# Projecting the second attention's keys and first queries inside the expert loop

## The chip, the cores and the metric

The kernel runs on one core of one Trainium2 chip. What is measured is the time of one execution on the device in microseconds (us); lower is better. Engines are named as in the profile: PE is TensorE, ACT is ScalarE, DVE is VectorE, POOL is GpSimd, SP is the queue that starts transfers. Each engine works through its own instructions in program order, and semaphores tie the engines together.

## The reference

Two layers act on 2048 tokens of 128 features. Layer 0: layer norm, an attention of 8 heads over 2048 context rows, and a mixture of 16 experts (4 chosen for each token) with a shared expert. Layer 1: layer norm, an attention of 16 heads of 8 features within each of 32 batches of 64 tokens, then an MLP and a feed-forward with ternary weights. The change concerns the border between the experts and the second attention:

```
x = x + ffn(layernorm(x))                     # experts: c = gate weights, a = silu(x w1) * (x w3), y = (a c) w2
q = layernorm(x) @ Wq + bq;  k = ctx @ Wk + bk;  v = ctx @ Wv + bv      # by 16 heads of 8
scores = q k^T / sqrt(8);  attn = softmax(scores);  out = attn v
```

The keys come from the context alone; the queries need the normalised x of their own token chunk.

## The kernel before

Tokens are worked in four chunks of 512. A matmul with high precision is three matmuls (`mm3`): high part by high part, high by low, low by high; the high part is a copy rounded to fp32r, the low part the rest. PSUM has eight banks of 512 columns.

The expert loop has U = 36 units, nine for each chunk (eight hold two experts each, the ninth the shared one). In step u TensorE computes the two hidden products of unit u (`hidden`, banks 0 to 3), spreads the gate weights (`coefs`, banks 4 and 5, not for the ninth), and multiplies unit u-2 by w2 (`moe_y`), which adds up in bank 6 for even and bank 7 for odd chunks. ScalarE does Silu of unit u, then the high part act_hi of unit u-1; VectorE multiplies (`moe_act`), GpSimd makes act_lo (VectorE for some units). The bank of 6 and 7 that no chunk adds up in is free for work between units: projections of values (`values_rows`, at the units in V_AT), the turn of gate weights (`coefs_turn`, at COEF_LAST), the turn back of a finished chunk (`turn_back`), which VectorE adds to x (`add_back`, one unit later), followed by statistics and centring for the next layer norm. These places in the order are written out by hand as unit numbers.

Behind the loop come the last chunk's turn back, add-back, statistics and centring, the key projections of four chunks in full fp32 (line 1556), the turns of all normalised chunks (line 1559), the first queries, and the masking of keys by head (VectorE for chunk 0, line 1136, GpSimd for the rest, line 522). Keys are stored four times, each copy with all but some heads set to zero; queries twice, by parity.

The second attention has NU = 16 units of two batches. In step u TensorE computes the scores of unit u (`scores1`, line 1580, two pairs of banks in turn), then turns the probabilities of unit u-3 (`probs_turn`, banks 4 and 5) and multiplies them by the values (`values1`, line 1595), which waits for ScalarE's copies. VectorE takes row maxima and subtracts (`soft1`, lines 1143 and 1146), and sums unit u-1 (`sums1`, line 1150). GpSimd divides. ScalarE has exp (`exp1`, line 735) and copies the turned probabilities out of PSUM (`turn_out`). Its order before, in step u:

```
for v in values_units(u):
    turn_out(v)
if u < NU and u != U1_LAG:
    exp1(u)
```

with U1_LAG = 3. In step 3 alone the queries of chunks 1 to 3 are written first, then exp, then the copies of units 0 and 1; step 4 has no copies.

Of the kernel before, what the change touches and what calls it, by code (L numbers as in the profile page):

```python
# [13 lines left out]
def two_layer_xattn_ffn(nc: bass.Bass, t, out):  # L14
# [39 lines left out]
    with stack:  # L54
# [118 lines left out]
        sb("attention_operands", [P, 2 * W])  # L173
        sb("attention_operands_too", [P, 2 * W - 64])
# [4 lines left out]
        kT1 = sb("kT1", [P, B, HP, M])  # L179

        qT1 = sb("qT1", [P, B, 2, M])


        UW = 4 * GU * 2 * M
        p1_own = sb("p1", [P, 2 * UW])
        p1 = [a.rearrange("p (e b g k) -> p e b g k", e=2, b=2, g=GU) for a in (
# [35 lines left out]
        kT_done, kT_copied, k0_masked, k_masked, v_done, v_copied = sems("kv1", "k k_copied k0_masked k_masked v v_copied")  # L222
# [37 lines left out]
        def values_units(u):  # L260

            return [0, 1] if u == U1_LAG else [u - U1_LAG] if u > U1_LAG + 1 else []
# [5 lines left out]
        def q1_bank(n):  # L268


            return n if n == 0 else 4 + n
# [4 lines left out]
        LN2_LAST, COEF_MORE, GATES_LAST, COEF_LAST = 4, 7, 6, 19  # L276
        V_AT = (2, 3, 8, 9, 10, 15, 16, 17)
# [37 lines left out]
        def values_bank(r):  # L315

            return 7 if V_AT[r] < FT + 2 else 6

# [19 lines left out]
        def ln_bank(k, n):  # L338

            if k == 2:  # L340
                return MX_BANK if n == 2 else Q_BANK
            return Q_BANK if k == 1 and n >= 2 else LN_BANK[k] + n
# [33 lines left out]
        def _(pool):  # L376
# [142 lines left out]
            def mask_keys(n, j):  # L519

                pool.wait_ge(kT_copied, n + 1)
                pool.tensor_scalar(batches(kT1, n)[:, :, j, :], act_f[:, n].rearrange("p (b m) -> p b m", m=M),
                                   mask_pair[:, j:j + 1], None, ALU.mult).then_inc(k_masked, 1)

# [26 lines left out]
        def _(act):  # L551
# [129 lines left out]

            def moe_high(u):
# [9 lines left out]
            for u in range(U + 4):  # L692
# [18 lines left out]
            load_function(ACT.Exp)  # L711
            def k1_out(n):

                act.wait_ge(kT_done, n + 1)
                copy(act_f[:, n], ps[:, n, :]).then_inc(kT_copied, 1)

            k1_out(0)
            k1_out(1)
            for n in range(NC):
                ln_high(3, n)  # L720
            def q1_out(n):
                act.wait_ge(q1_done, n + 1)
                for r in range(2):
                    last = nc.scalar.activation(batches(qT1, n)[:, :, r, :], by_batch(q1_bank(n)), ACT.Identity,
                                                scale=mask2[:, r:r + 1], bias=bq_odd[:, r:r + 1])
                last.then_inc(q1_copied, 1)

            q1_out(0)
            k1_out(2)
            k1_out(3)  # L730

# [95 lines left out]
        def _(dve):  # L827
# [307 lines left out]
            for j in range(HP):  # L1135
                nc.vector.tensor_scalar(batches(kT1, 0)[:, :, j, :], act_f[:, 0].rearrange("p (b m) -> p b m", m=M),
                                        mask_pair[:, j:j + 1], None, ALU.mult).then_inc(k0_masked, 1)

# [99 lines left out]
        def _(pe):  # L1238
# [130 lines left out]
            def moe_y(u):  # L1369
# [151 lines left out]

            for u in range(U + 2):
# [15 lines left out]
                if u in V_AT:  # L1538
# [217 lines left out]
```

## Time and profile before

| what | value |
| --- | --- |
| median of 3 runs | 1207.85 us (1207.14 to 1209.04) |
| profiled execution | 1208.53 us, span 1206.8 us |
| PE busy | 1131.4 us (94%) |
| DVE busy | 869.5 us (72%) |
| ACT busy | 684.4 us (57%) |
| POOL busy | 325.7 us (27%) |
| chain that ended last | PE 81%, DVE 13%, ACT 2%, issue 2% |

The span is the time from the first to the last instruction in the trace; the rest of the execution's time lies around it. Times inside the trace are counted from the span's start. The first attention takes the first 940 us or so and is the same in both kernels; the expert loop ends near 1055 us, the second attention near 1137 us. A busy TensorE is not one at its peak, as the ends of its matmuls are modelled and overlap.

### The profile page before, as it was taken

The page shows a single profiled execution, that of the slowest core. Times are in us where ns is not written, and L with a number is a line of the kernel's source. Part 1 is how long each engine was busy: PE and PEld are TensorE (multiplying, and loading weights), DVE is VectorE, ACT ScalarE, POOL GpSimd, SP SyncE. Part 2 cuts the span into 40 slices and gives each one's busy share as a digit, 9 for nine tenths or more (in the row PEclk, how much of TensorE's full clock was granted, in tenths as well). Part 3 has the DMA queues.
Part 4 walks back from the last instruction along what each step waited for, and adds up shares of the span by engine and source line. Part 5 has one row for each costly group of instructions (what it writes and reads, how often), then busy time and mean ns, then how long its engine had stood idle before and what let it go on. Part 6 is the DMA issues. An engine that isn't in the chain of part 4 may idle for free.

```text
span 1206.8 us, 16034 instructions
## 1 busy us (share of the span) xinstructions
PE 1131.4 (94%) x5356; PEld 842.3 (70%) x5356; DVE 869.5 (72%) x1546; ACT 684.4 (57%) x844; POOL 325.7 (27%) x226
## 2 busy tenths in 40 slices
PE   5899999999999999999999999999999989967767
PEld 3667777777777777777777777777777667644546
DVE  5777777666677777777766667777777766778878
ACT  3555565566656555565556655556556555455655
POOL 5532221332211111111111221112111234465531
PEclk9899999999999999999999999999999999979878
DMA  6000000000000000000000000000000000000001
GB/s 169 20 21 20 3 9 2 1 1 0 0 0 0 0 0 0 0 0 0 0 0 0 0 0 0 0 0 1 1 1 1 1 1 1 1 1 2 1 1 35
DMA packets 8974, 8.75 MB, mean 7 GB/s; under 512 B 3011, under 2 KB 7686, under 8 KB 8838
## 3 DMA queue, kind: packets, MB, share of 16 engines
q1 hardware_dynamic: 4758, 6.40, 1.7%
q10 hardware_dynamic: 4176, 1.84, 0.6%
q8 instruction: 23, 0.38, 0.1%
q14 instruction: 17, 0.14, 0.0%
HBM read 7.19 MB, written 1.05 MB: 7 GB/s over the span
## 4 chain that ended last, share of the span: by engine, by line
PE 81%; DVE 13%; ACT 2%; issue 2%; DMA 1%; POOL 0%; DVEq 0%; ACTq 0%
PE ps L1243 21%; PE ps L1245 21%; PE ps L1244 21%; PE ps L1271 10%; PE ps L1513 2%; DVE max_part L897 2%; DVE p_lo L912 2%; DVE x_centred L858 1%; DVE gmax L1143 1%; PE ps L1250 1%; DVE tile_stats L839 1%; DMA ctxT<-in_ctxT_dram 1%; DVE gsum L1150 1%; PE ps L1277 1%; ACT x_centred L553 1%
## 5 line engine op out<-in xcount | busy, mean ns | idle before, releaser
L592 ACT ACTIVATE p_hi<-ps 128x1024 fp32r<-128x1024 f32 x256 | 262.8, 1026 | 366.8 <-PE ps L1245 366.8
L897 DVE TENSOR_REDUCE max_part<-ps 128x1 f32<-128x512 f32 x512 | 337.0, 685 | 86.0 <-PE ps L1271 85.9
L471 POOL TENSOR_TENSOR p_lo<-p_full,p_hi 128x1024 fp32r<-128x1024 f32 x64 | 152.1, 2397 | 686.7 <-ACT p_full L598 686.7
L598 ACT ACTIVATE p_full<-ps 128x1024 f32<-128x1024 f32 x256 | 261.0, 1019 | 0.0
L912 DVE TENSOR_TENSOR p_lo<-p_full,p_hi 128x1024 fp32r<-128x1024 f32 x192 | 240.4, 1252 | 1.0
L1271 PE MATMUL ps<-ctxT_hi,q_hi 96*128 96x512 f32 x512 | 206.7, 413 | 9.7 <-DVE max_part L897 9.2
L1243 PE MATMUL ps<-q_hi,ctxT_hi 100*128 100x512 f32 x512 | 206.4, 403 | 0.9 <-DVE q_hi L907 0.9
L1243 PE MATMUL ps<-p_hi,ctx_hi 128*97 128x512 f32 x512 | 204.9, 400 | 0.6 <-DVE p_lo L912 0.6
L1245 PE MATMUL ps<-q_hi,ctxT_lo 100*128 100x512 f32 x512 | 202.7, 396 | 0.0
L1244 PE MATMUL ps<-q_lo,ctxT_hi 100*128 100x512 f32 x512 | 202.3, 395 | 0.0
L1245 PE MATMUL ps<-p_hi,ctx_lo 128*97 128x512 f32 x512 | 201.9, 394 | 0.0
L1244 PE MATMUL ps<-p_lo,ctx_hi 128*97 128x512 f32 x512 | 201.8, 394 | 0.0
L1271 PEld LDWEIGHTS ps<-ctxT_hi,q_hi 96*128 96x128 f32 x512 | 97.1, 190 | 55.4 <-DVE max_part L897 31.5
L918 DVE RECIPROCAL recip_den<-ps 128x4 f32<-128x4 f32 x32 | 5.9, 183 | 166.2 <-PE ps L1513 166.2
L1243 PEld LDWEIGHTS ps<-q_hi,ctxT_hi 100*128 100x128 f32 x512 | 97.4, 190 | 23.6 <-DVE q_hi L907 1.2
L1244 PEld LDWEIGHTS ps<-q_lo,ctxT_hi 100*128 100x128 f32 x512 | 97.8, 191 | 21.2
L1245 PEld LDWEIGHTS ps<-q_hi,ctxT_lo 100*128 100x128 f32 x512 | 96.5, 189 | 22.3
L1243 PEld LDWEIGHTS ps<-p_hi,ctx_hi 128*97 128x97 f32 x512 | 83.7, 163 | 39.6 <-DVE p_lo L912 9.0
L1245 PEld LDWEIGHTS ps<-p_hi,ctx_lo 128*97 128x97 f32 x512 | 83.2, 163 | 35.3
L1244 PEld LDWEIGHTS ps<-p_lo,ctx_hi 128*97 128x97 f32 x512 | 84.2, 164 | 30.9
L515 POOL TENSOR_TENSOR act_lo<-act_full,act_hi 128x512 fp32r<-128x512 f32 x31 | 40.0, 1291 | 79.7 <-ACT act_hi L553 79.7
L642 ACT ACTIVATE act_gate<-ps 128x512 f32<-128x512 f32 x36 | 21.5, 597 | 47.4 <-PE ps L1245 47.3
(247 smaller groups left out, 1271.7 us busy)
## 6 DMA issues: line engine op xcount, KB each, us to landing
weight_stage<-in_w_dram SPq DMA_DIRECT2D x3, 576.0 KB, 3.4
x_tok<-in_x_dram ACTq DMA_DIRECT2D x4, 256.0 KB, 6.1
out_dram<-x_tok SPq DMA_DIRECT2D x4, 256.0 KB, 2.3
ctx_k<-in_ctx_dram ACTq DMA_DIRECT2D x1, 768.0 KB, 15.0
ctxT<-in_ctxT_dram SPq DMA_DIRECT2D x1, 768.0 KB, 9.4
wq0T<-in_wq_dram SPq DMA_DIRECT2D x1, 512.0 KB, 3.8
wo<-in_wo_dram SPq DMA_DIRECT2D x1, 512.0 KB, 11.2
wk0T<-in_wk_dram SPq DMA_DIRECT2D x1, 384.0 KB, 5.1
```

What stands on the lines that cost most here:

```text
L471: pool.tensor_tensor(p_lo[:, j % 4, :], p_f[:, j % 2, :], f32(p_hi[:, j % 4, :]), ALU.subtract).then_inc(pl_pool_done, 1)
L515: pool.tensor_tensor(act_lo[:, u % 4, :], act_f[:, u % 4, :], f32(act_hi[:, u % 4, :]), ALU.subtract).then_inc(alo_pool_done, 1)
L592: nc.scalar.activation(p_hi[:, j % 4, :], src, ACT.Exp, scale=SCORE0).then_inc(ph_done, 1)
L598: nc.scalar.activation(p_f[:, j % 2, :], src, ACT.Exp, scale=SCORE0).then_inc(pf_done, 1)
L642: nc.scalar.activation(act_g[:, u % 2, :], ps[:, u % 2, :], ACT.Silu).then_inc(gate_done, 1)
L897: nc.vector.reduce_max(mx_part[:, k // NC, k % NC:k % NC + 1], ps[:, max_bank(k, first), :], axis=AX).then_inc(mx_read, 1)
L912: nc.vector.tensor_tensor(p_lo[:, j % 4, :], p_f[:, j % 2, :], f32(p_hi[:, j % 4, :]), ALU.subtract).then_inc(pl_done, 1)
L1243: mm(o, l_hi, r_hi, start=start, stop=False)
L1244: mm(o, l_hi, r_lo, start=False, stop=False)
L1245: return mm(o, l_lo, r_hi, start=False, stop=stop)
L1271: mm(ps[:, max_bank(k, first), :], q_hi[0:C, i % 2, qt * P:(qt + 1) * P], ctxT_hi[0:C, kc * W:(kc + 1) * W], start=True, stop=True).then_i ...
L1513: last = mm(y_out[:, k, 0:D + 1], o_sb[:, k * P:(k + 1) * P], b_h, start=True, stop=True)
```

## The change

Keys are projected inside the expert loop, at units 16, 24, 32 and 34, and masked by ScalarE straight from PSUM, in two halves of two activations in the two units behind. The turns of chunks 0 to 2 for the third layer norm come at units 18, 27 and 36, the queries of chunks 0 and 1 at units 21 and 30. All of these use the free one of banks 6 and 7, with waits that keep them apart; some value projections and the last turn of gate weights move to other units. The last chunk's turn back, add-back, statistics, centring and queries, and the queries of chunk 2, lie between the attention's first units. The attention's ScalarE order changes, and unit 1 has its copies in step 4. GpSimd's and VectorE's masking go. Two tensors change places in memory.

```
         def values_units(u):
-            return [0, 1] if u == U1_LAG else [u - U1_LAG] if u > U1_LAG + 1 else []
+            return [u - U1_LAG] if u >= U1_LAG else []
         def q1_bank(n):
-            return n if n == 0 else 4 + n
+            return 7 if n == 0 else 6
-        LN2_LAST, COEF_MORE, GATES_LAST, COEF_LAST = 4, 7, 6, 19
-        V_AT = (2, 3, 8, 9, 10, 15, 16, 17)
+        LN2_LAST, COEF_MORE, GATES_LAST, COEF_LAST = 4, 7, 6, 14
+        V_AT = (2, 3, 8, 9, 10, 12, 15, 23)
+        K_AT = (16, 24, 32, 34)
+        LN3_TURN = (18, 27, 36)
+        Q1_AT = (21, 30)
+        K_BANK = (6, 7, 6, 6)
...
# GpSimd
-            pool.wait_ge(masks_done, 1)
-            for j in range(HP):
-                mask_keys(1, j)
             for u in range(NU):
-                if u < 2 * HP:
-                    mask_keys(2 + u // HP, u % HP)
...
# ScalarE
+            def k1_out(n, part):
+                act.wait_ge(kT_done, n + 1)
+                if n + part == 0:
+                    act.wait_ge(masks_done, 1)
+                for j in range(part * HP // 2, (part + 1) * HP // 2):
+                    nc.scalar.activation(batches(kT1, n)[:, :, j, :], by_batch(K_BANK[n]), ACT.Copy,
+                                         scale=mask_pair[:, j:j + 1]).then_inc(k_masked, 1)
...
+                for n in range(NC):
+                    if u in (K_AT[n] + 1, K_AT[n] + 2):
+                        k1_out(n, u - K_AT[n] - 1)
+                if u - 1 in LN3_TURN:
+                    ln_high(3, LN3_TURN.index(u - 1))
+                if u - 1 in Q1_AT:
+                    q1_out(Q1_AT.index(u - 1))
...
                 if 1 <= u <= U:
                     moe_high(u - 1)
+                if u == U + 1:
+                    load_function(ACT.Exp)
...
             for u in range(NU + U1_LAG):
                 if u > U1_LAG + 1 and (u - U1_LAG) % 2 == 0:
                     pick_even((u - U1_LAG - 2) // 2)
+                if u == U1_LAG - 1:
+                    q1_out(2)
                 if u == U1_LAG:
-                    for n in range(1, NC):
-                        q1_out(n)
+                    ln_high(3, 3)
+                if u < NU:
                     exp1(u)
+                if u == U1_LAG:
+                    q1_out(3)
                 for v in values_units(u):
                     turn_out(v)
-                if u < NU and u != U1_LAG:
-                    exp1(u)
...
# VectorE
-            add_back(0, NC - 1, 6 + (NC - 1) % 2)
-            ln_scale(3, NC - 1)
-            for n in range(NC):
-                ln_low(3, n)
...
+                if u - 1 in LN3_TURN[0:2]:
+                    ln_low(3, LN3_TURN.index(u - 1))
+            ln_low(3, 2)
...
             for u in range(NU + U1_LAG):
+                if u == U1_LAG - 1:
+                    ln_scale(3, 3)
+                if u == U1_LAG:
+                    ln_low(3, 3)
                 if u < NU:
                     soft1(u)
+                if u == 0:
+                    add_back(0, NC - 1, 6 + (NC - 1) % 2)
...
# TensorE
                 if u == 2 * FT:
                     pe.wait_ge(cT_copied, NC)
+                    pe.wait_ge(v_copied, 7)
+                    pe.wait_ge(ln_lo, 2 * NC + 1)
+                if u == 3 * FT:
+                    pe.wait_ge(ln_lo, 2 * NC + 2)
...
                     if u == V_AT[5]:
-                        pe.wait_ge(x_ready, 1)
+                        pe.wait_ge(Y_copied, 1)
+                    if u == V_AT[6]:
+                        pe.wait_ge(cT_copied, NC)
+                    if u == V_AT[7]:
+                        pe.wait_ge(x_ready, 2)
                     values_rows(V_AT.index(u))
                 if u == COEF_LAST:
-                    pe.wait_ge(v_copied, 8)
+                    pe.wait_ge(x_ready, 1)
                     coefs_turn(3)
+                if u in K_AT:
+                    n = K_AT.index(u)
+                    pe.wait_ge(*((v_copied, 7), (v_copied, 8), (x_ready, 3), (k_masked, 3 * HP))[n])
+                    mm(ps[:, K_BANK[n], :], wk1[:], chunk(ctxT[0:C + 1, :], n), start=True, stop=True).then_inc(kT_done, 1)
+                if u in LN3_TURN:
+                    n = LN3_TURN.index(u)
+                    pe.wait_ge(k_masked, (1, 2, 4)[n] * HP)
+                    ln_turn(3, n)
+                if u in Q1_AT:
+                    n = Q1_AT.index(u)
+                    pe.wait_ge(Y_copied, n + 2)
+                    project1(n)
                 if u >= LN3_AT - 1 and (u - LN3_AT + 1) % FT == 0 and u < U:
+                    pe.wait_ge(*((v_copied, 6), (q1_copied, 1), (q1_copied, 2))[(u - LN3_AT + 1) // FT])
                     turn_back(Y_copied, (u - LN3_AT + 1) // FT, 6 + (u - LN3_AT + 1) // FT % 2)
-            turn_back(Y_copied, NC - 1, 6 + (NC - 1) % 2)
-            for n in range(NC):
-                mm(ps[:, n, :], wk1[:], chunk(ctxT[0:C + 1, :], n), start=True, stop=True).then_inc(kT_done, 1)
-            for n in range(NC):
-                ln_turn(3, n)
...
-                pe.wait_ge(*((sub_done, u - 1) if u >= 2 else (kT_copied, 2 * u + 2)))
+                pe.wait_ge(*((sub_done, u - 1) if u >= 2 else (a_done if u else gate_done, U)))
...
             for u in range(NU + U1_LAG):
                 if u < NU:
                     scores1(u)
+                if u == 1:
+                    turn_back(Y_copied, NC - 1, 6 + (NC - 1) % 2)
+                    project1(2)
+                if u == U1_LAG - 1:
+                    pe.wait_ge(x_ready, NC)
+                    ln_turn(3, 3)
                 if u == U1_LAG:
-                    for n in range(1, NC):
-                        project1(n)
+                    pe.wait_ge(q1_copied, 3)
+                    project1(3)
                     pe.wait_ge(q1_copied, NC)
```

## Rows read from the trace of the kernel before

**Rows 1.** TensorE's timeline, expert loop: start, us, engine, line, operation, out<-in, count
```profile
996.66 0.40 PE L1243 MATMUL ps<-xT_hi,expert_weights 128*128 128x512 f32 x1
...
1044.57 0.40 PE L1243 MATMUL ps<-xT_hi,expert_weights 128*128 128x512 f32 x1
...
1048.49 0.40 PE L1243 MATMUL ps<-act_hi,expert_weights 128*128 128x512 f32 x1
...
1049.19 0.40 PE L1243 MATMUL ps<-xT_hi,expert_weights 128*128 128x512 f32 x1
...
1055.95 3.60 PE L1556 MATMUL ps<-ctxT,wk 97*128 97x512 f32 x8
```

**Rows 2.** Timelines of ScalarE and GpSimd, unit 33; in brackets idle time before, and releaser
```profile
1045.46 0.60 ACT L642 ACTIVATE act_gate<-ps 128x512 f32<-128x512 f32 x1 [1.20 <-PE ps L1245]
1045.96 0.62 ACT L553 ACTIVATE act_hi<-act_full 128x512 fp32r<-128x512 f32 x1
...
1046.66 1.30 POOL L515 TENSOR_TENSOR act_lo<-act_full,act_hi 128x512 fp32r<-128x512 f32 x1 [1.01 <-ACT act_hi L553]
```

**Rows 3.** The chain that ended last, in order of time: start, us, what
```profile
1041.98 0.44 PE ps L1250 x4
...
1066.42 2.10 PE ps L1580 x8
...
1078.26 4.02 ACT qT L724 x6
```

**Rows 4.** VectorE's timeline, second attention
```profile
1068.55 1.23 DVE L1143 TENSOR_REDUCE gmax<-ps 128x16 f32<-128x1024 f32 x1 [2.18 <-PE ps L1580]
...
1079.69 1.22 DVE L1146 TENSOR_TENSOR spare<-ps,gmax 128x1024 f32<-128x1024 f32 x1
...
1088.92 1.23 DVE L1143 TENSOR_REDUCE gmax<-ps 128x16 f32<-128x1024 f32 x1 [6.58 <-PE ps L1580]
1090.18 1.23 DVE L1146 TENSOR_TENSOR weight_stage<-ps,gmax 128x1024 f32<-128x1024 f32 x1
...
1133.47 1.23 DVE L1146 TENSOR_TENSOR spare<-ps,gmax 128x1024 f32<-128x1024 f32 x1
```

**Rows 5.** VectorE's timeline, expert loop and the gap behind it
```profile
997.77 0.68 DVE L1091 TENSOR_TENSOR x_tok<-x_tok,ps 128x512 f32<-128x512 f32 x1
...
1045.21 0.68 DVE L1091 TENSOR_TENSOR x_tok<-x_tok,ps 128x512 f32<-128x512 f32 x1
...
1052.04 1.11 DVE L858 TENSOR_SCALAR x_centred<-x_tok,mean_var,row_scale 128x128 f32<-128x128 f32 x4
...
1056.15 0.69 DVE L1091 TENSOR_TENSOR x_tok<-x_tok,ps 128x512 f32<-128x512 f32 x1 [2.40 <-PE ps L1250]
...
1058.19 0.17 DVE L844 TENSOR_SCALAR row_var<-mean_var 128x4 f32<-128x4 f32 x1
```

**Rows 6.** TensorE's timeline, second attention
```profile
1082.32 1.97 PE L1250 MATMUL ps<-ident,p 128*128 128x128 f32 x8 [4.58 <-ACT qT L724]
...
1087.73 2.00 PE L1580 MATMUL ps<-kT,qT 64*128 64x256 f32 x16
...
1096.78 0.91 PE L1595 MATMUL ps<-x_centred,V 128*32 128x128 f32 x16 [0.39 <-ACT x_centred L553]
1097.62 1.14 PE L1580 MATMUL ps<-kT,qT 64*128 64x256 f32 x8
```

**Rows 7.** ScalarE's timeline, second attention
```profile
1095.18 1.06 ACT L735 ACTIVATE ternary_raw<-ternary_raw 128x1024 f32<-128x1024 f32 x1 [1.36 <-DVE ternary_raw L1146]
1096.15 1.06 ACT L553 ACTIVATE x_centred<-ps 128x512 f32<-128x512 f32 x2
```

**Rows 8.** Busy us by stretch (PE, PEld, DVE, ACT, POOL, count), granted clock, DMA share, GB/s
```profile
1066.50:1074.50 8.00, 6.81 (x30) 4.50 (x32) 5.89 (x5) 2.10 (x2) 1.29 (x1) 0.50 0.01 2
1092.00:1108.00 16.00, 11.76 (x128) 7.45 (x128) 15.72 (x19) 9.12 (x15) 13.77 (x8) 1.00 0.01 2
```

More of the change, by code:

```diff
@@ L172, in two_layer_xattn_ffn @@
         act_g = sb("act_gate", [P, 2, W])
-        sb("attention_operands", [P, 2 * W])
-        sb("attention_operands_too", [P, 2 * W - 64])
+        sb("early_queries", [P, N])
         cT = sb("coef_T", [P, N], F32R)
@@ L178, in two_layer_xattn_ffn @@
         sb = sb_in(x1)
-        kT1 = sb("kT1", [P, B, HP, M])
-        qT1 = sb("qT1", [P, B, 2, M])
         UW = 4 * GU * 2 * M
         p1_own = sb("p1", [P, 2 * UW])
+        qT1 = sb("qT1", [P, B, 2, M])
+        kT1 = sb("kT1", [P, B, HP, M])
         p1 = [a.rearrange("p (e b g k) -> p e b g k", e=2, b=2, g=GU) for a in (
@@ L221, in two_layer_xattn_ffn @@
             "att", "q_projected q_hi q_lo A_current o_copied y recip_den")
-        kT_done, kT_copied, k0_masked, k_masked, v_done, v_copied = sems("kv1", "k k_copied k0_masked k_masked v v_copied")
+        kT_done, k_masked, v_done, v_copied = sems("kv1", "k k_masked v v_copied")
         lg_done, sh_done, ex_done, coef_done, cT_done, cT_copied, route_zero = sems(
@@ L315, in values_bank @@
         def values_bank(r):
-            return 7 if V_AT[r] < FT + 2 else 6
+            return 6 if r in (5, 6) else 7
         def coefs_bank(n):
@@ L341, in ln_bank @@
                 return MX_BANK if n == 2 else Q_BANK
+            if k == 3:
+                return 6 + n % 2
             return Q_BANK if k == 1 and n >= 2 else LN_BANK[k] + n
@@ L517, in _ @@
             inverse_root(3, NC - 1)
[L519 to L523, printed above, removed]
             def o1_low(n):
@@ L680, in _, with q1_out @@
             silu(1)
+            def k1_out(n, part):
[5 more added lines that the diff above has]
+                                         scale=mask_pair[:, j:j + 1]).then_inc(k_masked, 1)
+            def q1_out(n):
+                act.wait_ge(q1_done, n + 1)
+                for r in range(2):
+                    last = nc.scalar.activation(batches(qT1, n)[:, :, r, :], by_batch(q1_bank(n)), ACT.Identity,
+                                                scale=mask2[:, r:r + 1], bias=bq_odd[:, r:r + 1])
+                last.then_inc(q1_copied, 1)
             def moe_high(u):
@@ L707, in _ @@
                     moe_high(u - 1)
+                if u == U + 1:
+                    load_function(ACT.Exp)
                 if u >= 3 and (u - 3) % FT == FT - 1:
                     moe_out((u - 3) // FT)
[L711 to L718, printed above, removed]
-            for n in range(NC):
[L720 to L730, printed above, removed]
             def exp1(u):
@@ L1130, in _ @@
                     ln_scale(3, n)
-            add_back(0, NC - 1, 6 + (NC - 1) % 2)
-            ln_scale(3, NC - 1)
-            for n in range(NC):
-                ln_low(3, n)
-            for j in range(HP):
-                nc.vector.tensor_scalar(batches(kT1, 0)[:, :, j, :], act_f[:, 0].rearrange("p (b m) -> p b m", m=M),
-                                        mask_pair[:, j:j + 1], None, ALU.mult).then_inc(k0_masked, 1)
+                if u - 1 in LN3_TURN[0:2]:
+                    ln_low(3, LN3_TURN.index(u - 1))
+            ln_low(3, 2)
             def soft1(u):
@@ L1519, in _, with project1 @@
             pe_body(H0 - 1, last_head=True)
+            def project1(n):
+                pe.wait_ge(ln_lo, 2 * NC + n + 1)
+                mm3(ps[:, q1_bank(n), :], wq1_hi[:], wq1_lo[:], chunk(xT_hi, n), chunk(xT_lo, n)).then_inc(q1_done, 1)
             for u in range(U + 2):
@@ L1551, in _ @@
                     turn_back(Y_copied, (u - LN3_AT + 1) // FT, 6 + (u - LN3_AT + 1) // FT % 2)
-            turn_back(Y_copied, NC - 1, 6 + (NC - 1) % 2)
-            for n in range(NC):
-                mm(ps[:, n, :], wk1[:], chunk(ctxT[0:C + 1, :], n), start=True, stop=True).then_inc(kT_done, 1)
-            for n in range(NC):
-                ln_turn(3, n)
-            def project1(n):
-                pe.wait_ge(ln_lo, 2 * NC + n + 1 if n == 0 else 3 * NC)
-                mm3(ps[:, q1_bank(n), :], wq1_hi[:], wq1_lo[:], chunk(xT_hi, n), chunk(xT_lo, n)).then_inc(q1_done, 1)
@@ L1566, in _ @@
[L1566 to L1567 removed]
             def scores1(u):
                 if u % 4 == 0:
[L1572 removed]
+                    pe.wait_ge(k_masked, HP * (u // 4 + 1))
                     pe.wait_ge(q1_copied, u // 4 + 1)
[L1575 removed]
+                pe.wait_ge(*((sub_done, u - 1) if u >= 2 else (a_done if u else gate_done, U)))
```

3 lines of the change are left out of this document (removed).

## The prediction

> **What bounds the kernel now.** I read the page first: its slices show TensorE at 0.9 or more until the expert loop ends, and looser after. The change touches only the stretch from expert unit 12 to the end of the second attention, so what counts there is which wait ends last, and I went to the timelines of that stretch, engine by engine.
>
> In the expert loop TensorE sets the pace. Two units are 4.62 us apart (1044.57 to 1049.19), 2.31 each, with no idle time [rows 1]. A unit's ten matmuls go by at 0.23 each. ScalarE's part hangs in a chain with little room: Silu starts 0.89 after the unit's first matmul, the copy to act_hi 0.50 later, GpSimd's act_lo runs from 1046.66 to 1047.96, and TensorE uses it at 1048.49 [rows 1, 2]. So that chain has 0.5 us to spare; whatever ScalarE does between Silu and the copy beyond 0.5 us stops TensorE.
>
> After the loop comes a gap: the first scores of the attention start at 1066.42 and VectorE's first maximum at 1068.55 [rows 3, 4]. From there VectorE sets the pace: it works without a pause to 1082.3, then idles 6.58 us (at u = 3, while ScalarE writes three chunks of queries and TensorE turns two units' probabilities), then runs unbroken again. I count by the end of the subtraction of unit u, called s(u): s(3) = 1079.69 + 1.22 = 1080.91, s(4) = 1090.18 + 1.23 = 1091.41, s(15) = 1133.47 + 1.23 = 1134.70 [rows 4]. So the eleven units after s(4) take 43.3 us, 3.94 each: VectorE's own work.
>
> **The change part by part.**
>
> *TensorE work put into the loop.* Four key projections, 0.86 each (3.43 us for the four, of the 3.60 of their row) and about 0.1 to get in and out of full fp32: 3.8. Two turns of the normalised rows at 0.44 [rows 3]: 0.9. Two query projections of three matmuls, 0.70 each, as long as the three from 1048.49 to 1049.19 [rows 1]: 1.4. Together 6.1, all exposed, because TensorE has no idle time there. The eight value projections only move.
>
> *New waits of TensorE on VectorE.* At unit 14 the coefficient turn now needs the add-back of the same unit, since both use bank 6. In the kernel before, TensorE left that unit at 996.66 and the add-back ended at 997.77 + 0.68 = 998.45 [rows 1, 5]: 1.8 of waiting. At unit 32 the key projection waits for the add-back likewise: 1045.21 + 0.68 - 1044.57 = 1.3; unit 23, with a value projection, is the same pattern. Sum 4.4. Behind the waiting instruction stands the next unit's first matmul, so nothing fills the time.
>
> *New work of ScalarE in the loop.* A half of the key masking is two activations over 512 columns with a scale per partition. No row before shows one; a query activation with scale and bias takes 0.67 (4.02 for six) [rows 3], a plain act_hi copy 0.50 to 0.62 [rows 2]. I take 0.58, so 1.16 a half (1.0 to 1.3). With 0.5 of room, the first half of each pair stops TensorE by 0.65, or by 0.9 where the unit behind it has no broadcast matmul (0.23 less room): 0.9, 0.9 and 0.65 for the pairs at units 17, 25 and 33. The second half finds TensorE already late. A pair of query activations is 1.34, and the turn back of the same unit now waits for it: 0.89 + 0.50 + 1.34 + 0.1 = 2.83 after the unit's start against 2.31, 0.55 each at units 22 and 31. Sum 3.5. One row of high-part copy per chunk (0.5) just fits into the room.
>
> Loop: 6.1 + 4.4 + 3.5 = 14.0. Some of these waits fall where the kernel before waits shortly too, so I take 13 (10 to 16). The last unit starts at 1049.19 + 13 = 1062.2. From there: Silu 0.9, to the masking 0.5, masking 1.16, act_hi 0.62, low part 0.7 (as long as an addition of that shape), centring 1.11 [rows 5], low part 0.7, three matmuls 0.8, scores 1.2: 7.7. First maximum at 1069.9, against 1068.55. So the gap closes, and the loop has already used up what that gives: +1.3.
>
> *The first units of the attention.* Before, s(3) came 12.36 after the first maximum. Now VectorE also does, in between, the add-back and statistics of the last chunk, 2.2 (1056.15 to 1058.36) [rows 5], its centring, 1.11 or more beside GpSimd (I take 1.4), the low part 0.7, and waits about 0.3 for the high part, which stands behind exp(2) on ScalarE. So 17.0, s(3) at 1086.9. Then ScalarE does exp(3), 1.08, and the last queries, 1.44; TensorE waits for these at 1089.4 before it turns any probabilities. Turning a unit took 1.97 after such a wait [rows 6], the second copy 0.6, its values 0.65, then scores to maximum 1.19 (1087.73 to 1088.92), maximum to end of subtraction 2.49 (1088.92 to 1091.41). s(4) = 1096.3, against 1091.41: +4.9. The idle time at u = 3 has shrunk less than the added work has grown.
>
> *The order on ScalarE.* This edit is small in the diff and is the one that decides. Before, ScalarE at step u copied out the turned probabilities of unit u-3 and then waited for s(u) to do exp(u). Now exp(u) stands first, at every step. ScalarE works in program order, so the copies wait for s(u). TensorE's values of unit u-3 wait for the copies, and the scores of unit u+1 stand behind these values on TensorE. VectorE needs these scores for s(u+1). That closes a ring: s(u) to exp 0.02; exp to first copy 0.97 (1095.18 to 1096.15) [rows 7]; first copy to scores 1.47 (1096.15 to 1097.62) [rows 6, 7]; scores to maximum 1.19; maximum to s(u+1) 2.49 [rows 4, 6]. Sum 6.14 us a unit, against 3.94. VectorE's sums and GpSimd's normalising fit inside. In the trace before, the same pieces lie one step earlier: the copies follow exp(5), and the scores at 1097.62 are those of unit 7, so they are done nearly two us before VectorE asks.
>
> The 6.14 is at full clock. In the ring TensorE works about 3.1 us of each 6.1 and otherwise stands. The granted clock was 0.50 from 1066.5 to 1074.5, behind the gap, and 1.00 from 1092 to 1108, where TensorE was busy 11.8 of 16 us [rows 8]. At the lower level scores to maximum took 2.13 (1066.42 to 1068.55) [rows 3, 4] and two batches of values half as long again: 7.6 a unit. I take 6.9, between. The Trainium skill ("TensorE: Matmul & The Clock Gate", section on a second HAM failure mode) says that short idle times of TensorE between groups of matmuls, again and again, make the clock swing between its levels; by that the ring would be between the two ends too, and were the clock to hold at full level instead, the sum below would be 8 us lower.
>
> Eleven units: 11 x (6.9 - 3.94) = 32.6 (24.2 at 6.14, 40.3 at 7.6). Behind s(15) TensorE still has the values of unit 12 to do, which were done before: 0 to 2.2, I take 2.
>
> GpSimd loses its twelve masking passes in the attention; it waited for VectorE there, so I cost that at nothing. The table load for exp moves into the loop's end, ahead of the last copy out; it lies beside the last expert matmuls and the first maximum, and if that cover is gone it costs its 1.3.
>
> **Sum.** 4.9 + 32.6 + 2 = 39.5 us. Against the profiled execution's own 1208.53 this gives 1248. (That execution lies 0.7 above the median of the runs shown, within their spread.)
>
> **The rivals.**
>
> 1. *The ring doesn't bind*, because the copies get ahead of exp or the scores ahead of the values, and VectorE keeps its 3.94. Then only +4.9 and about 1 remain: 1214. For it: VectorE had nearly two us in hand before. Against it: each step of the ring is an engine's own program order.
>
> 2. *Faster.* TensorE absorbs the new waits in the loop, so that it grows by 6.1 alone: last unit at 1055.3, first maximum 7.2 later at 1062.5, 6.0 earlier than before. VectorE then loses its idle 6.58 and gains 4.4 of work: 2.2 more. 1208.5 - 8.2 = 1200. It needs the ring to stay under 3.94 + 8.2/11 = 4.7 us a unit; for it speaks that nearly all that lies from the key projections at 1055.95 [rows 1] to the first maximum, 12.6 us, moves away; against it the room of 0.5 in the loop and the ring's 6.14.
>
> 3. *The clock decides the size.* Full level throughout: 4.9 + 24.2 + 2, 1240. Lower level throughout: 4.9 + 40.3 + 2, 1256. Both are inside the first case's range.
>
> **How the numbers follow.** My forecast (ring of 6.1 to 7.6) has 0.85, with rival 3 inside it; rival 1 has 0.07; rival 2 has 0.05; a loop that loses more than 16 us beside the ring, above 1260, 0.03. The predicted time is 1248. Low end: full clock, a loop 3 us shorter, nothing behind s(15): 1208.5 + 1.9 + 24.2 = 1234.6. High end: lower clock, a loop 3 us longer, 2.2 behind: 1208.5 + 7.9 + 40.3 + 2.2 = 1259. So 1234 to 1260. A measurement of this kernel tells about 0.2% (2.4 us) from no change. Faster has rival 2's 0.05; within 0.2% gets 0.01, a mix of rival 2's loop with a little of the ring; slower has 0.94.
>
> **What would show it.** In the changed kernel's timeline of the attention: VectorE idle about 2 us or more before each maximum from unit 5 on, released by the scores; ScalarE's two copies right behind each exp and TensorE's values behind these; subtractions 6 to 7.6 us apart. In the loop: TensorE waits of 1.3 to 1.8 at units 14, 23 and 32 put down to the add-back, and of 0.5 to 0.9 behind the masking. First maximum near 1070, s(4) near 1096. I am wrong if the subtractions are 4 us apart, or if the first maximum comes before 1065.

## The result and the profile after

The changed kernel takes 1251.19 us (median of 4 runs, 1250.07 to 1251.43) against 1208.24 before (4 runs, 1207.14 to 1209.04): a ratio of 1.0354, with a 95% interval of 1.0336 to 1.0372. The profiled execution took 1251.12 with a span of 1249.4, which is 42.6 more than the 1206.8 before. The forecast was 1248, in a range of 1234 to 1260.

The page of the changed kernel (its busy times, then TensorE's busy share and the granted clock in 40 slices of 31 us):

```profile
PE 1147.5 (92%) x5356; PEld 848.1 (68%) x5356; DVE 866.7 (69%) x1542; ACT 691.0 (55%) x856; POOL 305.9 (24%) x214
...
PE   5899999999999999999999999999999899566667
...
PEclk9999999999999999999999999999999999766688
```

The busy times say little: VectorE has 2.8 us less to do than before, TensorE 16 more although its work is the same. The slices say where to look: up to the end of the expert loop hardly anything differs, and then come five slices in which TensorE's busy share is 0.5 or 0.6, four of them with a clock of 0.6 or 0.7. (In the kernel before, the slices at these places have 0.6 to 0.9, with a clock of 0.7 to 0.9.)

VectorE's timeline of the second attention shows the loss (start, us, engine, line, operation, out<-in; in brackets the idle time before, and what ended it):

```profile
1070.22 1.23 DVE L1134 TENSOR_REDUCE gmax<-ps 128x16 f32<-128x1024 f32 x1 [0.65 <-PE ps L1586]
...
1078.54 2.66 DVE L854 TENSOR_SCALAR x_centred<-x_tok,mean_var,row_scale 128x128 f32<-128x128 f32 x4
...
1087.05 1.23 DVE L1137 TENSOR_TENSOR spare<-ps,gmax 128x1024 f32<-128x1024 f32 x1
...
1096.12 1.23 DVE L1134 TENSOR_REDUCE gmax<-ps 128x16 f32<-128x1024 f32 x1 [6.43 <-PE ps L1586]
1097.38 1.23 DVE L1137 TENSOR_TENSOR weight_stage<-ps,gmax 128x1024 f32<-128x1024 f32 x1
...
1103.43 1.23 DVE L1134 TENSOR_REDUCE gmax<-ps 128x16 f32<-128x1024 f32 x1 [3.42 <-PE ps L1586]
...
1110.74 1.23 DVE L1134 TENSOR_REDUCE gmax<-ps 128x16 f32<-128x1024 f32 x1 [3.11 <-PE ps L1586]
...
1174.21 1.23 DVE L1137 TENSOR_TENSOR spare<-ps,gmax 128x1024 f32<-128x1024 f32 x1
```

Against [rows 4]: the first maximum is 1.67 later, s(4) is 1097.38 + 1.23 = 1098.61, 7.20 later, and from unit 5 on VectorE idles more than two us before every maximum, released by the scores. s(15) is 1174.21 + 1.23 = 1175.44. So the eleven units took 76.83 us, 6.98 each, instead of 43.29: 33.5 lost there. From s(15) to the end of the span it is 74.0 instead of 72.1. The sum is 7.2 + 33.5 + 1.9 = 42.6, the whole difference of the spans.

ScalarE's timeline: one half of the key masking in the loop with the act_hi copy behind it, then one turn of the ring in the attention:

```profile
1057.67 1.26 ACT L678 ACTIVATE kT<-ps,mask_pair 128x512 f32<-128x512 f32 x2
1058.81 0.64 ACT L543 ACTIVATE act_hi<-act_full 128x512 fp32r<-128x512 f32 x1
...
1098.63 1.06 ACT L729 ACTIVATE weight_stage<-weight_stage 128x1024 f32<-128x1024 f32 x1 [5.28 <-DVE weight_stage L1137]
1099.60 1.07 ACT L543 ACTIVATE x_centred<-ps 128x512 f32<-128x512 f32 x2
```

TensorE's timeline: the waits in the loop (at units 14, 18, 22, 23, 26, 31, 32 and 34, in that order), then the last unit's start (1062.12), the scores of unit 4, and the ring. In step u TensorE multiplies unit u-2 by w2, so the stalls at 18, 26 and 34 are for units 16, 24 and 32, whose act_hi copies ScalarE makes behind the masking at 17, 25 and 33:

```profile
999.91 0.66 PE L1414 MATMUL ps<-ident,spare 128*128 128x128 f32 x4 [1.74 <-DVE x_tok L1087]
...
1011.77 0.50 PE L1240 MATMUL ps<-act_hi,expert_weights 128*128 128x512 f32 x1 [0.73 <-POOL act_lo L516]
...
1023.62 0.66 PE L1247 MATMUL ps<-ident,y_T 128*128 128x128 f32 x4 [0.41 <-ACT qT L684]
...
1027.82 1.09 PE L1396 MATMUL ps<-wv,ctxT 97*64 97x128 f32 x16 [1.22 <-DVE x_tok L1087]
...
1036.76 0.50 PE L1240 MATMUL ps<-act_hi,expert_weights 128*128 128x512 f32 x1 [0.73 <-POOL act_lo L516]
...
1051.11 0.66 PE L1247 MATMUL ps<-ident,y_T 128*128 128x128 f32 x4 [0.41 <-ACT qT L684]
...
1055.31 1.12 PE L1562 MATMUL ps<-ctxT,wk 97*128 97x512 f32 x2 [1.22 <-DVE x_tok L1087]
...
1060.86 0.50 PE L1240 MATMUL ps<-act_hi,expert_weights 128*128 128x512 f32 x1 [0.50 <-POOL act_lo L516]
...
1062.12 0.80 PE L1240 MATMUL ps<-xT_hi,expert_weights 128*128 128x512 f32 x1
...
1093.99 2.08 PE L1586 MATMUL ps<-kT,qT 64*128 64x256 f32 x8
...
1100.23 1.15 PE L1601 MATMUL ps<-x_centred,V 128*32 128x128 f32 x16 [2.95 <-ACT x_centred L543]
1101.30 2.08 PE L1586 MATMUL ps<-kT,qT 64*128 64x256 f32 x8
```

One turn of the ring can be read across the three engines: s(4) at 1098.61, exp at 1098.63, the copies behind it at 1099.60, the values that waited for them at 1100.23, the scores of unit 5 behind the values at 1101.30, the maximum of unit 5 at 1103.43.

The stretches between one s(u) and the next, by busy time and granted clock (busy us of PE, PEld, DVE, ACT and POOL with counts, the clock, DMA share, GB/s):

```profile
1098.61:1105.92 7.31, 4.18 (x32) 2.44 (x32) 3.83 (x5) 2.50 (x4) 1.90 (x1) 0.77 0.00 0
1105.92:1113.22 7.30, 5.05 (x32) 3.16 (x32) 4.12 (x6) 2.03 (x3) 1.90 (x1) 0.55 0.02 3
1113.22:1120.54 7.32, 5.05 (x32) 3.16 (x32) 3.84 (x6) 2.50 (x4) 1.90 (x1) 0.51 0.00 0
1120.54:1126.92 6.38, 4.08 (x32) 2.57 (x32) 4.12 (x6) 2.03 (x3) 1.90 (x1) 0.75 0.00 0
...
1134.24:1140.68 6.44, 4.13 (x32) 2.57 (x32) 4.13 (x6) 2.03 (x3) 1.90 (x1) 0.74 0.01 3
```

Of the eleven units seven took 7.30 to 7.32 and four 6.28 to 6.55. The short ones have a granted clock of 0.74 to 0.77, six of the long ones 0.50 to 0.55. The first long one, with 0.77, shows that the mean over a unit can mislead: from its values at 1100.23 to the maximum at 1103.43, the part that the ring waits for, the clock was 0.53, and from there to s(5) it was 1.00. A mean of 6.98 is a mixture of long and short units.

### The profile page after: what moved, and what is told of

Read it like the earlier page. It is cut to its first block and busy times, and to the rows that moved or that the text cites. A ratio compares the mean times of both kernels' runs of the same rounds, so it can differ in the third digit from the quotient of the medians.

```text
span 1249.4 us, 16042 instructions
## 1 busy us (share of the span) xinstructions
PE 1147.5 (92%) x5356; PEld 848.1 (68%) x5356; DVE 866.7 (69%) x1542; ACT 691.0 (55%) x856; POOL 305.9 (24%) x214
## 3 DMA queue, kind: packets, MB, share of 16 engines
HBM read 7.19 MB, written 1.05 MB: 7 GB/s over the span
```

## The experiments

Nine kernels were run. Each is compared with the kernel before on the same chip; ratios are given with their 95% interval.

### Undoing the order on ScalarE alone

```diff
@@ ScalarE, second attention (of the changed kernel)
-                if u < NU:
+                if u <= U1_LAG:
                     exp1(u)
...
                 for v in values_units(u):
                     turn_out(v)
+                if U1_LAG < u < NU:
+                    exp1(u)
```

> The changed kernel with one edit undone: from the attention's step 4 on, ScalarE copies the turned probabilities of unit u-3 before it does exp of unit u, as in the kernel before. Theory (the order on ScalarE closes a ring through TensorE): subtractions about 3.9 us apart from unit 5 on instead of 6.98, eleven units 33 us less, and about 2 us less behind the last subtraction: 1214 to 1220 us. Rival (the longer loop and the pieces between the first units make the loss): stays above 1240 us.

Measured: 1214.75 us (1213.91 to 1215.37), a ratio of 1.0056 (1.0039 to 1.0073). VectorE's timeline of this kernel:

```profile
1095.86 1.23 DVE L1136 TENSOR_REDUCE gmax<-ps 128x16 f32<-128x1024 f32 x1 [6.43 <-PE ps L1588]
...
1099.67 1.16 DVE L1136 TENSOR_REDUCE gmax<-ps 128x16 f32<-128x1024 f32 x1
...
1103.73 1.21 DVE L1136 TENSOR_REDUCE gmax<-ps 128x16 f32<-128x1024 f32 x1
...
1140.31 1.23 DVE L1139 TENSOR_TENSOR spare<-ps,gmax 128x1024 f32<-128x1024 f32 x1
```

The brackets with idle time are gone behind unit 4: from s(4) = 1098.33 to s(15) = 1141.54 it is 43.2 us, 3.93 each, as before the change. The 6.43 of idle time ahead of unit 4 stay. So the order on ScalarE costs 1251.2 - 1214.8 = 36 us, and all else in the change about 7.

### The order on ScalarE in the kernel before

```diff
@@ ScalarE, second attention (of the kernel before)
-                for v in values_units(u):
-                    turn_out(v)
                 if u < NU and u != U1_LAG:
                     exp1(u)
+                for v in values_units(u):
+                    turn_out(v)
```

> The kernel before with that one edit made: in every step of the attention exp of unit u stands before the copies of unit u-3. Everything else as before. Theory: from s(6) on the ring binds, ten units at 6.1 to 7.6 us instead of 3.94, and about 2 us behind: 1234 to 1247 us, near 1240. Rival: the order costs little by itself, VectorE keeps 3.94 us a unit: under 1213 us.

Measured: 1241.74 us (1239.14 to 1243.12), 1.0281 (1.0264 to 1.0299). VectorE's timeline:

```profile
1090.85 1.16 DVE L1143 TENSOR_REDUCE gmax<-ps 128x16 f32<-128x1024 f32 x1
...
1098.09 1.23 DVE L1143 TENSOR_REDUCE gmax<-ps 128x16 f32<-128x1024 f32 x1 [3.11 <-PE ps L1580]
...
1105.41 1.23 DVE L1143 TENSOR_REDUCE gmax<-ps 128x16 f32<-128x1024 f32 x1 [3.42 <-PE ps L1580]
```

The same idle times appear, with nothing else of the change in the kernel. They begin one unit later: at u = 3 the kernel before already handles two units of probabilities together, so the ring closes at unit 6, has ten turns, of 7.01 each, and costs 34 us in all. With TensorE's order as it is, the edit is both necessary (the run above) and enough (this one).

### Breaking the ring at another of its links

If the ring is the cause, it must fall wherever it is cut. This kernel keeps exp first on ScalarE and changes TensorE's order: the scores of unit u+1 go ahead of the turn and the values of unit u-3.

```diff
@@ TensorE, second attention (of the changed kernel)
-                if u < NU:
+                if u <= U1_LAG:
                     scores1(u)
+                elif u + 1 < NU:
+                    scores1(u + 1)
...
                     project1(3)
+                    scores1(U1_LAG + 1)
                     pe.wait_ge(q1_copied, NC)
```

> The changed kernel, its ScalarE order kept (exp first), but TensorE does the scores of unit u+1 ahead of the turn and values of unit u-3, from unit 4 on. Theory (the ring closes through the scores standing behind the values on TensorE): opened there, VectorE keeps about 3.9 us a unit, and part of its 6.4 us of idle time before unit 4 goes: 1209 to 1218 us. Rival (exp ahead of the copies costs by itself, wherever the scores stand): above 1240 us.

Measured: 1213.34 us (1211.04 to 1214.99), 1.0043 (1.0027 to 1.0059). VectorE's timeline:

```profile
1090.48 1.23 DVE L1134 TENSOR_REDUCE gmax<-ps 128x16 f32<-128x1024 f32 x1
...
1096.19 1.23 DVE L1134 TENSOR_REDUCE gmax<-ps 128x16 f32<-128x1024 f32 x1 [1.82 <-PE ps L1586]
```

The idle time ahead of unit 4 is gone as well, since the scores of unit 4 no longer stand behind the wait for the last queries; 1.82 of it come back at unit 5. s(4) is 1092.97 and s(15) 1137.97. That is 3.6 earlier than with ScalarE's old order, but the end doesn't get it: in the profiled executions it is 75.3 from s(15) to the end here and 70.7 there, and the medians are 1.4 apart. With exp first, the copies and values of more units are left when the last subtraction ends.

### The clock's share of the ring

To see what the clock does to the ring, TensorE's idle time in it is filled with work that changes nothing: each turn of probabilities is done three times into the same place.

```diff
@@ TensorE, second attention (of the changed kernel)
-                turn(lambda g: unit(batch // 2)[:, g // GU, batch % 2, g % GU, :], 4 + batch % 2).then_inc(pT_done, 1)
+                for _ in range(3):
+                    last = turn(lambda g: unit(batch // 2)[:, g // GU, batch % 2, g % GU, :], 4 + batch % 2)
+                last.then_inc(pT_done, 1)
```

> The changed kernel, with each turn of probabilities done three times over into the same bank and announced after the last: TensorE works where it stood and waited for the copies, and nothing that VectorE or ScalarE does changes. Theory (the ring is 6.1 us at full clock, and the low granted clock behind each idle time makes it 7): the granted clock in the ring rises towards 1.00, units come near 6.2 us, 1240 to 1245 us. Rival (the clock is not what lengthens the ring, or the extra turns come into its way): 1251 us or more.

Measured: 1245.72 us (1244.02 to 1246.93), 1.0314 (1.0297 to 1.0331): with more work the kernel is 5.5 us faster than the changed one, if 0.7 above the upper end of what was expected. TensorE's timeline, and below it the windows of 64 us of the ring here and in the changed kernel:

```profile
1100.70 0.91 PE L1603 MATMUL ps<-x_centred,V 128*32 128x128 f32 x16 [1.39 <-ACT x_centred L543]
1101.54 1.13 PE L1586 MATMUL ps<-kT,qT 64*128 64x256 f32 x8
1102.61 2.84 PE L1247 MATMUL ps<-ident,spare 128*128 128x128 f32 x24
1106.84 0.91 PE L1603 MATMUL ps<-x_centred,V 128*32 128x128 f32 x16 [1.39 <-ACT x_centred L543]
```

```profile
1100.00:1164.00 64.00, 48.75 (x505) 37.12 (x505) 40.24 (x47) 25.30 (x41) 22.34 (x13) 1.00 0.00 1
```

```profile
1100.00:1164.00 64.00, 42.34 (x306) 26.36 (x308) 36.00 (x42) 22.32 (x36) 20.02 (x11) 0.63 0.00 1
```

The clock is 1.00 instead of 0.63, and each of the eleven units takes 6.12 to 6.15 us, the ring's length at full clock (the sum in the prediction was 6.14). So of the 3.05 us that a unit loses, the order takes 2.2 and the clock 0.85. Of the 9.4 us that the faster ring saves over eleven units the kernel keeps 5.5: some goes ahead of unit 4 (VectorE idles 8.67 there, the first turns being three times as long) and some behind s(15) (75.8 to the end).

### The waits for the add-back in the loop

The kernel with ScalarE's old order, with one thing more: VectorE does the add-back of a chunk before the products of the same unit instead of behind them.

```diff
@@ VectorE, expert loop (of the changed kernel with ScalarE's old order)
             for u in range(U + 1):
+                n, step = divmod(u - LN3_AT, FT)
+                if 0 <= n < NC - 1 and step == 0:
+                    add_back(0, n, 6 + n % 2, stats=False)
                 if u < U:
                     moe_act(u)
...
-                n, step = divmod(u - LN3_AT, FT)
-                if 0 <= n < NC - 1 and step == 0:
-                    add_back(0, n, 6 + n % 2, stats=False)
```

> The kernel of e1 (changed kernel with ScalarE's old order), and in the expert loop VectorE does the add-back of a finished chunk ahead of the unit's own products instead of behind them. Theory (TensorE's three waits for the add-back, 1.7 and twice 1.2 us, are lost on the path): these waits go, 4 us less than e1's 1214.8, so 1210 to 1212 us. Rival (they are cover for ScalarE's masking and come back as waits for act_lo): within 1 us of e1.

Measured: 1211.47 us (1210.76 to 1212.17), 1.0021 (1.0011 to 1.0030), against 1.0056 without it; a difference of 0.0035 is 4.2 us. In TensorE's timeline one wait for the add-back is left of three:

```profile
1000.14 0.66 PE L1416 MATMUL ps<-ident,spare 128*128 128x128 f32 x4 [0.44 <-DVE x_tok L1089]
```

1.74 has become 0.44 and the two of 1.22 are gone: 3.74 less waiting in the loop, while the stalls behind ScalarE are as they were. The first maximum comes 2.35 earlier than without the edit (1067.61 against 1069.96), in an execution in which TensorE came to unit 14's turn 1.8 later (at 999.70 against 997.88); counted from there the gain is 4.2. So these waits were on the path in full.

### Scores ahead in the kernel before

The 6.58 of idle time ahead of unit 4 [rows 4] was there before the change too. This kernel is the kernel before, with TensorE's scores of unit u+1 ahead of the turns from unit 4 on, and nothing moved into the loop.

```diff
@@ TensorE, second attention (of the kernel before)
-                if u < NU:
+                if u <= U1_LAG:
                     scores1(u)
+                elif u + 1 < NU:
+                    scores1(u + 1)
                 if u == U1_LAG:
                     for n in range(1, NC):
                         project1(n)
+                    scores1(U1_LAG + 1)
                     pe.wait_ge(q1_copied, NC)
```

> The kernel before, with the scores of unit u+1 put ahead of the turn and values of unit u-3 on TensorE from unit 4 on, and nothing else. Theory (the 6.6 us that VectorE idles in step 3 come from scores standing behind two units' values): VectorE can do unit 4 meanwhile, 3 to 5 us less: 1203 to 1205 us. Rival (the idle time only moves behind unit 4): 1207 to 1209 us.

Measured: 1204.51 us (1203.41 to 1205.37), 0.9968 (0.9957 to 0.9979). VectorE's timeline:

```profile
1081.97 1.16 DVE L1143 TENSOR_REDUCE gmax<-ps 128x16 f32<-128x1024 f32 x1
...
1088.74 1.23 DVE L1143 TENSOR_REDUCE gmax<-ps 128x16 f32<-128x1024 f32 x1 [2.94 <-PE ps L1580]
```

The 6.58 became 2.94, one unit later: the scores of unit 5 now stand behind the wait for the queries. s(15) comes 4.2 earlier than before, and the median is 4.5 lower.

### The change with its order put right

The changed kernel with four edits: ScalarE's old order, the add-back first, scores ahead, and the first half of each key masking behind the act_hi copy of its unit instead of ahead of it. The wait for the last queries also moves on TensorE, from ahead of the first turn of probabilities to behind it.

```diff
@@ ScalarE, expert loop (of the changed kernel; the other edits as above)
-                    if u in (K_AT[n] + 1, K_AT[n] + 2):
-                        k1_out(n, u - K_AT[n] - 1)
+                    if u == K_AT[n] + 2:
+                        k1_out(n, 1)
...
                     moe_high(u - 1)
+                if u - 1 in K_AT:
+                    k1_out(K_AT.index(u - 1), 0)
@@ TensorE, second attention
-                    pe.wait_ge(q1_copied, NC)
+                    scores1(U1_LAG + 1)
                 for v in values_units(u):
...
                         probs_turn(2 * v + b)
+                    if v == 0:
+                        pe.wait_ge(q1_copied, NC)
```

> The changed kernel with four edits: ScalarE's old order, add-back ahead of the products, scores of the next unit ahead of the values, and the first half of each key masking behind the copy to act_hi (the last wait for queries moved behind the turn of unit 0). Theory: 4 us from the add-back, 3 to 4 from the idle time before unit 4, 1 to 2 from the masking, off 1214.8: 1204 to 1208 us, at or under the kernel before. Rival (the loop's added work and the last chunk's pieces cost more than the gap): above 1209 us.

Measured: 1203.33 us (1202.03 to 1205.07), 0.9957 (0.9943 to 0.9971). VectorE's timeline:

```profile
1065.23 1.23 DVE L1138 TENSOR_REDUCE gmax<-ps 128x16 f32<-128x1024 f32 x1 [1.31 <-PE ps L1590]
...
1084.72 1.22 DVE L1138 TENSOR_REDUCE gmax<-ps 128x16 f32<-128x1024 f32 x1
...
1129.22 1.22 DVE L1141 TENSOR_TENSOR spare<-ps,gmax 128x1024 f32<-128x1024 f32 x1
```

The first maximum comes 3.3 earlier than before, there is no idle time ahead of unit 4, and s(15) is 1130.44, 4.3 earlier. This beats both kernels, the one before by 0.4%, and lies just under the expected 1204 to 1208. But the kernel of the section above, with nothing moved, gets 0.9968 on the same chip, and the two intervals overlap: what moving the projections into the loop is worth by itself can't be told from nothing here. The masking edit does only part of what it was for: of the three stalls of 0.73, 0.73 and 0.50, the first became 0.31 and the last 0.23 (both now waits for the masking itself). The middle one, at unit 26, is gone, but one of 0.73 stands at unit 27 instead, behind the copy of unit 25, which still follows the second half of the masking; the kernel before has one of 0.62 at that unit. The first maximum's 3.3 us are used up again by the last chunk's add-back, statistics and centring between the first units.

### The centring beside GpSimd

The largest miss in the first units was the last chunk's centring: four instructions took 2.66 instead of the 1.4 taken. Here it moves one place, ahead of the reciprocal that releases GpSimd's first normalising pass: in the changed kernel, and in the kernel with all four edits.

```diff
@@ VectorE, second attention
-                if u == U1_LAG - 1:
-                    ln_scale(3, 3)
                 if u == U1_LAG:
                     ln_low(3, 3)
...
+                if u == U1_LAG - 2:
+                    ln_scale(3, 3)
                 if 1 <= u <= NU:
                     sums1(u - 1)
```

> The changed kernel with one line moved: VectorE centres the last chunk at step 1, between the subtraction of unit 1 and the sums of unit 0, before GpSimd's first normalising pass can start, instead of behind the reciprocal that releases that pass. Theory (one of the four centring instructions is held up for as long as GpSimd's pass of 1.90 us runs): the row of four goes from 2.66 to about 1.1 us, s(3) comes 1.5 us earlier, near 1086.8, s(4) near 1097.1, and the ring keeps 6.1 to 7.3 us a unit: 1248 to 1251, too little to tell by one time. Rival (the centring is slow there because of ScalarE's or TensorE's work, or because its rows have only just been written): the row stays at 2.2 to 2.7 and s(3) at 1088.3.

> The kernel with all four edits to the order, and the centring moved in the same way. Theory: no idle time of VectorE stands behind its third unit there, so the 1.5 us carry through to s(15), near 1128.9 instead of 1130.4, and to the end: 1201 to 1202.5 against 1203.3. Rival (some other wait takes it up before s(4), such as the turned rows of the last chunk): s(15) within 0.5 us of 1130.4 and the time within 1202.5 to 1204.

Measured: the changed kernel with it 1250.15 us (one run), the one with all four edits 1202.80 (1202.16 to 1204.81), 0.9960 (0.9946 to 0.9974). The instructions of the centring's line in that stretch, in the changed kernel and then with the centring moved (count, shortest, median and longest in ns, first and last start):

```profile
L854 DVE TENSOR_SCALAR x_centred<-x_tok,mean_var,row_scale x4: 254/334/1974, 1078.5 to 1080.9; 128x128 f32<-128x128 f32 x4
```

```profile
L854 DVE TENSOR_SCALAR x_centred<-x_tok,mean_var,row_scale x4: 336/341/343, 1078.3 to 1079.1; 128x128 f32<-128x128 f32 x4
```

GpSimd's timeline of the changed kernel has its pass at the same time:

```profile
1078.70 1.90 POOL L527 TENSOR_TENSOR p<-p,ginv 128x1024 f32<-128x1024 f32 x1 [2.79 <-DVE ginv L1144]
```

One of the four instructions had taken 1.97 us, about as long as GpSimd's pass that began at 1078.70. Where the centring begins 2.6 ahead of the pass, all four take 0.34, 1.11 together. The move also takes the centring away from ScalarE's query copies, which ran beside it before (1.43 from 1078.21). Two other centrings of the changed kernel, of chunks 1 and 2 in the expert loop, tell the two apart:

```profile
1037.70 2.18 DVE L854 TENSOR_SCALAR x_centred<-x_tok,mean_var,row_scale 128x128 f32<-128x128 f32 x4 [0.89 <-POOL row_scale L448]
...
1066.33 1.11 DVE L854 TENSOR_SCALAR x_centred<-x_tok,mean_var,row_scale 128x128 f32<-128x128 f32 x4
```

```profile
1037.74 1.29 POOL L516 TENSOR_TENSOR act_lo<-act_full,act_hi 128x512 fp32r<-128x512 f32 x1
```

The first has a GpSimd pass beside it and no work of ScalarE until 1038.45, and one of its four took 1.41; the second runs beside ScalarE's masking, with no GpSimd pass, and all four took 0.34 to 0.35. So it is the pass that counts. Not all of VectorE's instructions are held up: the maximum at 1085.80 ran almost wholly beside a pass (1.90 from 1085.08) and took 1.21, as without one.

From the first maximum to s(3) it is 16.45 us instead of 18.06; s(3) itself came at 1087.85, not near 1086.8, as the first maximum was 1.2 later in that execution. In the kernel with all four edits, s(15) comes 1.8 earlier than without the move, 0.6 of which was there already at the first maximum, and 0.6 is lost again behind s(15). The time is 0.3 above the expected 1201 to 1202.5; the ratio to the kernel before is the same within its interval. So the cause of the long centring is shown, and its worth for the whole kernel is not.

## Why the prediction came out as it did

**The ring** was predicted with its place, its links and its length, and was found so: s(u) to s(u+1) 6.98 against 6.9 taken, 6.13 at full clock against 6.14. That 6.9 came so close is luck in part: it was a choice between two ends, and no row fixed where between them; seven long units and four short ones made the mean. Of the 42.6 us the sum had 39.5: 32.6 for 33.5 in the ring, 4.9 for 7.2 ahead of it, and 2 for 1.9 behind it. One end was mis-sized: the lower clock was to give 7.6 and gave 7.31. From the first copy to the scores it is 1101.30 - 1099.60 = 1.70, where 1.47 had been read at full clock; the sum had let that stretch grow by more, taking the values as half as long again, while they went from 0.91 [rows 6] to 1.15.

**The clock in the ring.** It was taken to lie between its two levels, and it did: 0.63 over 64 us, 0.50 to 0.55 over six of the long units and 0.74 to 0.77 over the short ones. The Trainium skill ("TensorE: Matmul & The Clock Gate", section "A second HAM failure mode: psum-queue depth-cycling") tells of a kernel in which TensorE's frequent short idle times between groups of matmuls made the clock go back and forth; the trace agrees, with 0.53 and then 1.00 within the first unit of the ring. The run with each turn done three times shows the other side of it: with the idle time of a unit cut to the 1.39 ahead of its values, the clock stayed at 1.00.

**The loop.** Predicted: the last unit starts at 1062.2; it started at 1062.12. The last unit's start moved by 12.93. The three waits for the add-back were 1.74, 1.22 and 1.22, 4.2 against 4.4. The stalls behind the masking were 0.73, 0.73 and 0.50 against 0.9, 0.9 and 0.65, and those behind the queries 0.41 against 0.55 each: 2.8 against 3.5. These were a little over-sized, at a masking half of 1.14 (1057.67 to 1058.81) against 1.16, so the miss is in the room left, not in the masking. With 6.1 of work the waits give 13.1; the prediction's sum was 14.0, and 13 was taken on the ground that some waits replace old ones. They do: the kernel before has 0.29 and 0.62 of waiting at units 20 and 27, which the changed one has not. But then 12.93 - 6.96 + 0.91, about 6.9, is left for the added work and what is lost around the waits, where 6.1 was taken; that the last unit's start was met within 0.1 is two small errors cancelling.

**The first maximum** came at 1070.22 against 1069.9. The tail behind the last unit's start was 8.1 instead of 7.7. So most of the gap did close, and the loop did use it up.

**The first units** are the step that failed in size: s(4) came 2.3 later than predicted, at 1098.61 against 1096.3, so its term was 7.2, not 4.9. Two terms account for it. The centring took 2.66, not 1.4; here the prediction had guessed a light disturbance by GpSimd, and the runs show that one instruction waits for nearly all of GpSimd's pass. The trace of the kernel before had the price: its centrings at 1005.98 and 1030.00, beside GpSimd passes of 1.28 and 1.27, took 2.19 and 2.10, while the 1.11 of [rows 5] is one with no pass beside it. The Trainium skill ("SBUF — State Buffer", section "Who interferes with whom") says that VectorE and GpSimd share a pair of ports as an exclusive lock, that VectorE's `tensor_scalar` can be among the instructions that take it, and that whoever issues first holds it for the whole instruction, with the other blocked meanwhile; the 1.97 us of one instruction that began 0.01 behind a pass of 1.90 agree. A GpSimd instruction on 128x4 differs: beside the two of 1.05 and 1.01 us at 1159.76 and 1160.73 in the kernel before, the four of a centring took 0.34 to 0.35 each. And the scores ahead of unit 4 ran at the lower clock: the granted clock was 0.50 from 1093.99 to 1096.12, so from their start to the maximum it is 2.13, where 1.19 was taken from [rows 4, 6], a place with a granted clock of 1.00. That is 1.3 + 0.9, with 0.3 from the first maximum and 0.2 the other way.

**Behind s(15)** 2 was predicted, 1.9 came. It goes with exp first: in the profiled executions the stretch is 70.7 to 72.1 in every kernel with ScalarE's old order, and 74.0 to 75.8 in every one with exp first.

**The rivals.** That the ring doesn't bind was wrong, but its number, 1214, is what the kernel takes once the ring is cut (1214.75). That is luck in part: s(4) is then 6.9 later than before the change, and the stretch behind s(15) 1.4 shorter, where the rival had 4.9 and about 1 longer. The other side, 1200, needed the loop to absorb its waits and the ring to stay under 4.7; neither held. The kernel with all four edits, where most of both is arranged, takes 1203.33. That the clock sets the size within the range was right in kind: the run at full clock takes 1245.7, where the rival at full level throughout said 1240; there s(4) is 7.7 later than before the change instead of 4.9 (with the first turns three times as long), and the stretch behind s(15) 3.7 longer instead of 2, which makes 4.5 of the 5.7.

## What to carry to other kernels

Where engines run in program order, moving an instruction ahead of others on one engine can close a ring through two more: follow it round, from the instruction that now waits to those queued behind it, to who needs these, and add up one turn; if that is longer than the bound's own work per unit, the sum is the new pace. Work moved out of a gap is worth only what the gap's successor does not spend again: here 3.3 us at the first maximum came back as the last chunk's work between the first units, and a plain reordering of TensorE gave about as much without moving anything. In a stretch that waits often, price TensorE's work by rows at its lower clock, and VectorE's by rows beside the same GpSimd work.

## What was not expected of the hardware

Doing the turns of probabilities three times made the kernel 5.5 us faster than doing them once (1245.72 against 1251.19), because the granted clock rose from 0.63 to 1.00 over the ring. In the changed kernel the ring's clock did not settle: units of 7.3 and of 6.3 to 6.6 us followed each other in changing order. And a centring instruction of 0.34 us took 1.97 beside a GpSimd pass of 1.90: a slow-down of nearly six times that the mean of its group, 0.66 over four, all but hides.
